# A graph network's first layer by counted cells instead of gathered table rows, with GpSimd's one-hots in the sorting stage

## What was changed

`phase_first` becomes `phase_sort`: no table is gathered, the accumulator has 136 columns (attributes and counts), the layer's own arithmetic (`h`, its transpose, its self terms) leaves the loop, and the two one-hots of each slot are made by GpSimd with two instructions per slot where VectorE had two per group of five. `phase_second` becomes `phase_cells` and runs twice, for layer 0 and layer 1; layer 0 also turns each finished row tile and multiplies it by the self-loop weights of layer 1. The preparing stage no longer makes the table, and turns the embedded state into rows instead; `phase_table`, which makes the table, runs only in the wide program.

```diff
                 phase_prepare(nc, k)
                 renew(nc, k)
-                phase_first(nc, k)
+                phase_sort(nc, k)
                 renew(nc, k)
-                phase_second(nc, k)
+                phase_cells(nc, k, 0)
                 renew(nc, k)
+                phase_cells(nc, k, 1)
+                renew(nc, k)
+            phase_table(nc, k)
+            renew(nc, k)
...
-        rows = sb("rows", [P, SLOTS, GW])
+        rows = sb("rows", [P, SLOTS, AW])
...
         @block.gpsimd
         def _(e):
+            e.iota(grid[:, :], [[1, P]], base=0, channel_multiplier=0, allow_small_or_imprecise_dtypes=True)\
+             .then_inc(grid_made, 1)
+            e.wait_ge(grid_made, 1)
             with e.Fori(0, NT) as t:
+                e.wait_ge(hot_made, t * GROUPS)
+                e.tensor_copy(base[:, :], k.tbase[:, bass.ds(t, 1)]).then_inc(base_made, 1)
+                e.wait_ge(base_made, t + 1)
+                e.tensor_tensor(tile_rows[:, :], grid[:, :], base[:, :].to_broadcast([P, P]), ALU.subtract).then_inc(own_made, 1)
+                e.wait_ge(own_made, t + 1)
                 for g in range(GROUPS):
                     e.wait_ge(rec_in[g], (t + 1) * 16)
                     e.wait_ge(ring, t * GROUPS + (g + 1))
                     e.sem_inc(turn, 1)
                     for j in range(g * PER, (g + 1) * PER):
-                        e.indirect_dma_start(
-                            out=rows[:, j, 0:D], out_offset=None, in_=k.table_d[0],
-                            in_offset=bass.IndirectOffsetOnAxis(ap=recs[:, j, 4:5].bitcast(I32), axis=0),
-                        ).then_inc(gathered[g], 16)
+                        e.tensor_scalar(rows[:, j, D:], k.iota8[:, :], recs[:, j, 3:4], None, ALU.is_equal)
+                        m = e.tensor_scalar(hot[:, j, :], tile_rows[:, :], recs[:, j, 0:1], None, ALU.is_equal)
+                    m.then_inc(hot_made, 1)
...
-            def one_hots(t, g):
-
-                e.wait_ge(rec_in[g], (t + 1) * 16)
-                e.wait_ge(ring, t * GROUPS + (g + 1))
-                s = slice(g * PER, (g + 1) * PER)
-                e.tensor_tensor(hot[:, s, :], repeat(tile_rows, PER), spread(recs[:, s, 0], P), ALU.is_equal)
-                e.tensor_tensor(rows[:, s, 2 * D:], repeat(k.iota8[:, :], PER),
-                                spread(recs[:, s, 3], RELATIONS), ALU.is_equal).then_inc(hot_made, 1)
...
-                e.scalar_tensor_tensor(h[:, :], agg[:, 0:D], norm, k.self_[:, bass.ds(t, 1), :].rearrange("p a f -> p (a f)"),
-                                       ALU.mult, ALU.add)
...
-def phase_second(nc, k):
+def phase_cells(nc, k, l):
...
+                        if first_layer and not first and b == TURN_AT:
+                            turn_h(t - 1)
+                        if first_layer and not first and b == SELF_AT:
+                            self_term(t - 1)
```

More of the change, by code:

```diff
@@ L56 @@
 GW = 2 * D + RELATIONS
+AW = D + RELATIONS
 WC = NT * WIN
@@ L275, in phase_prepare @@
         tiles_made, tiles_out, rows_in = sem("tiles_made"), sem("tiles_out"), sem("rows_in")
-        wr_made, var_made = sem("wr_made"), sem("var_made")
-        ht_ps, ht_sb, t_ps, t_bank = sem("ht_ps"), sem("ht_sb"), sem("t_ps"), sem("t_bank")
-        t_out = [sem(f"t_out{i}") for i in range(TSLOTS)]
+        var_made = sem("var_made")
+        ht_ps, ht_sb, rows_ps, rows_kept = sem("ht_ps"), sem("ht_sb"), sem("rows_ps"), sem("rows_kept")
         block = ctx.enter_context(nc.Block())
@@ L372, in _ @@
                 e.wait_ge(ht_ps, tb + 1)
-                e.wait_ge(t_ps, tb * SEG)
                 e.activation(ht[:, :], ph[:, 0:SW], ACT.Identity, bias=bemb[:, 0:1]).then_inc(ht_sb, 1)
[L377 to L390, removed]
+                e.wait_ge(rows_ps, tb + 1)
+                e.activation(k.x[:, bass.ts(tb, SEG), :].rearrange("p t f -> p (t f)"), prow[:, 0:SW], ACT.Copy)
+                e.activation(k.self_[:, bass.ts(tb, SEG), :].rearrange("p t f -> p (t f)"), pself[:, 0:SW], ACT.Copy)
+                e.drain().then_inc(rows_kept, 1)
         @block.tensor
@@ L403, in _ @@
                 m.then_inc(ht_ps, 1)
+                e.wait_ge(rows_kept, tb)
                 e.wait_ge(ht_sb, tb + 1)
-                e.wait_ge(wr_made, 1)
                 for i in range(SEG):
[L407 to L414, removed]
+                    e.transpose(prow[:, i * P:(i + 1) * P], ht[:, i * P:(i + 1) * P], k.ident[:, :])
+                    m = e.matmul(pself[:, i * P:(i + 1) * P], ht[:, i * P:(i + 1) * P], k.loop[:, 0, :], start=True, stop=True)
+                m.then_inc(rows_ps, 1)
         @block.vector
@@ L572, in phase_first @@
         shotx = sb("shotx", [P, 2, P], F16)
[L573 to L574 removed]
+        last = sb("last", [P, 3])
+        lastr = sb("last_row", [1, 3, P])
         lastv = sb("last_values", [1, 4])
@@ L586, in phase_first @@
         eighths = count_up.rearrange("p (j e) -> p j e", e=RELATIONS)[:, :, 1]
-        tile_rows = count_bank[:, 2 * P:3 * P]
+        grid = sb("grid", [P, P])
+        tile_rows = sb("tile_rows", [P, P])
+        base = sb("base", [P, 1])
         flipped = pm[:, :].bitcast(F16)[:, 0:SW]
@@ L608, in phase_first @@
         last_made, last_ps, scale_made, scale_ps = sem("last_made"), sem("last_ps"), sem("scale_made"), sem("scale_ps")
-        turn, self_out, blank = sem("turn"), sem("self_out"), sem("blank")
+        turn = sem("turn")
+        blank, grid_made, base_made, own_made = sem("blank"), sem("grid_made"), sem("base_made"), sem("own_made")
         turned, by_dst_moved = sem("turned"), sem("by_dst_moved")
@@ L630, in _ @@
                      .then_inc(rec_in[g], 16)
-                    e.dma_start(rows[:, s, D:2 * D],
+                    e.dma_start(rows[:, s, 0:D],
                                 k.ins["edge_attr_128"][bass.ds(c * CHUNK, P * SLOTS), :]
@@ L711, in turn_counts @@
                 e.wait_ge(cnt_moved, t * (len(BLOCKS) * QUARTERS) + blocks_of(g) * QUARTERS)
-                if g == 0:
-                    e.wait_ge(t_sb, t + 1)
-                if g < len(FLIP_AT) or final:
+                if g == 4 and not final:
+                    e.wait_ge(key_out, t * 2 + 4)
+                else:
                     e.wait_ge(by_dst_moved, t * NSEG + g)
[L716 to L721, removed]
                 for i in range(SEG):
@@ L755, in tile @@
                     for j in range(g * PER, (g + 1) * PER):
-                        m = e.matmul(acc[:, 0:GW], hot[:, j, :], rows[:, j, :], start=j == 0, stop=j == SLOTS - 1)
+                        m = e.matmul(acc[:, 0:AW], hot[:, j, :], rows[:, j, :], start=j == 0, stop=j == SLOTS - 1)
                     m.then_inc(ring, 1)
@@ L797, in _ @@
             e.wait_ge(key_out, NT * 2)
-            for i in range(2):
+            for i in range(3):
                 m = e.transpose(sort[0:1, i * P:(i + 1) * P], last[:, i:i + 1], k.ident[:, :])
@@ L838, in tile @@
                     move_turned(t - 1, 4)
[L839 to L843, removed]
                     move_turned(t - 1, 5)
-                e.wait_ge(t_ps, t + 1)
-                e.activation(k.self_[:, bass.ds(t, 1), :], pm[:, P:2 * P], ACT.Copy).then_inc(t_sb, 1)
                 e.wait_ge(acc_free, t + 1)
-                e.dma_start(k.attr_d[:, bass.ds(t * P, P)], agg[:, D:2 * D]).then_inc(attr_out, 16)
+                e.dma_start(k.attr_d[:, bass.ds(t * P, P)], agg[:, 0:D]).then_inc(attr_out, 16)
                 if not first:
@@ L1024, in _, with tile @@
             e.memset(most_left[:, :], 0.0)
-            e.memset(one_row[:, :], 1.0)
+            e.memset(k.one_row[:, :], 1.0)
             e.memset(key_t[:, :, :], 0.0).then_inc(blank, 1)
             e.memset(far[:, :], -FAR).then_inc(blank, 1)
+            state = k.x[:, :, :].rearrange("p t f -> p (t f)")
+            e.tensor_reduce(last[:, 1:2], state, AX.X, ALU.max)
+            e.tensor_reduce(last[:, 2:3], state, AX.X, ALU.min)
             e.wait_ge(ring, GROUPS)
-            def tile(t, first, final):
+            def tile(t, first):
                 if not first:
@@ L1050, in tile @@
                 rows_of_slots(t)
-                if not final:
-                    own_rows(t + 1)
-                    one_hots(t + 1, 0)
-            own_rows(0)
-            one_hots(0, 0)
-            tile(0, True, False)
-            with e.Fori(1, NT - 1) as t:
-                tile(t, False, False)
-            tile(NT - 1, False, True)
+            tile(0, True)
+            with e.Fori(1, NT) as t:
+                tile(t, False)
             take(NT - 1)
@@ L1111, in phase_second @@
         lcur = sb("lcur", [P, 1], I32)
-        h = sb("h", [P, D])
+        hrow = sb("h", [P, D])
+        if first_layer:
+            ht = sb("ht", [P, P])
+            last = sb("last", [P, 1])
+            lastv = sb("last_values", [1, 2])
+            h_made, h_kept, ht_ps, ht_sb = sem("h_made"), sem("h_kept"), sem("ht_ps"), sem("ht_sb")
```

(161 more changed lines are left out.)

91 lines of the change are left out of this document (23 added, 68 removed).

## The computation

```python
h = x @ W_emb + b_emb
norm = _edge_norm(etype, dst, h.dtype)          # one value per destination, from its counts of edge types
for l in range(2):
    W = jnp.einsum('rb,bdf->rdf', w_coe[l], bases[l])
    T = jnp.einsum('nd,rdf->rnf', h, W)
    agg = jax.ops.segment_sum(T[etype, src] * norm, dst, num_segments=N)
    h = agg + h @ self_loop[l]
    h = bn_gamma[l] * (h - bn_mean[l]) * jax.lax.rsqrt(bn_var[l] + BN_EPS) + bn_beta[l]
    h = jax.nn.relu(h)
```

## Where the time went without the edit

| | before |
|---|---|
| time, median of 3 runs | 5462.99 us |
| span of the profiled execution | 6552.0 us |
| TensorE matmul busy | 4572.2 us (70%) |
| VectorE busy | 3824.8 us (58%) |
| ScalarE busy | 2467.8 us (38%) |
| GpSimd busy | 2455.4 us (37%) |

### One profiled run, no edit

How to read it: one execution, slowest core, us unless ns; L and a number is a source line. 1 busy time by engine, 2 the same in 40 slices (tenths; PEclk the granted TensorE clock), 3 DMA queues, 4 the chain that set the end, 5 groups by cost and what they waited for, 6 DMA issues and landing times. The chain is left out here.

```text
span 6552.0 us, 158080 instructions
## 1 busy us (share of the span) xinstructions
PE 4572.2 (70%) x54120; PEld 3412.4 (52%) x54121; DVE 3824.8 (58%) x8449; ACT 2467.8 (38%) x3932; POOL 2455.4 (37%) x2046
## 2 busy tenths in 40 slices
PE   5465666566665565666656499999989566666879
PEld 2244444444444444444444366666655366666768
DVE  4155555545554555555545566666650689999942
ACT  2123333223322323333323366666620355555700
POOL 0444454444544454444544000000000067777700
PEclk8777777777777777777777699999999777888889
DMA  5444444444444444444444422222259333444378
GB/s 196 141 127 142 142 146 144 132 131 132 147 135 135 142 141 141 140 138 147 143 136 140 143 77 79 77 79 76 79 186 300 105 148 148 157 157 157 108 238 282
DMA packets 678650, 935.71 MB, mean 143 GB/s; under 512 B 150867, under 2 KB 573374, under 8 KB 672542
## 3 DMA queue, kind: packets, MB, share of 16 engines
q1 hardware_dynamic: 469222, 545.66, 26.3%
q10 hardware_dynamic: 152888, 273.31, 11.4%
q0 software_dynamic: 56448, 115.72, 7.1%
HBM read 653.23 MB, written 281.17 MB: 143 GB/s over the span
## 5 line engine op out<-in xcount | busy, mean ns | idle before, releaser
L643 POOL DMA_INDIRECT f_rows<-table,f_recs x1715 | 1659.7, 968 | 1868.5 <-DMA f_recs<-edge_records 1209.6
L756 PE MATMUL f_acc<-f_rows,f_hot 128*128 128x264 f32 x3430 | 1126.6, 490 | 111.4 <-issue 62.8
L756 PEld LDWEIGHTS f_acc<-f_rows,f_hot 128*128 128x128 f32 x3430 | 815.4, 247 | 295.4 <-issue 95.0
L2083 PE MATMUL a_psum<-state_and_spare,a_weights 128*128 (+1 forms) x4802 | 662.0, 308 | 290.0 <-POOL a_weights L2033 165.6
L2033 POOL TENSOR_TENSOR a_weights<-a_powers,a_counts 128x896 f32<-128x896 f16 x245 | 730.4, 2988 | 284.6 <-ACT a_powers L2123 263.6
L2083 PEld LDWEIGHTS a_psum<-state_and_spare,a_weights 128*128 128x128 f32 x4802 | 651.8, 224 | 303.7 <-issue 204.7
L1240 ACT ACTIVATE g_grow<-g_gps 128x512 f16<-128x512 f32 x1225 | 667.1, 595 | 343.0 <-PE g_gps L1177 342.5
L816 ACT ACTIVATE f_counts_by_destination<-f_pm 128x896 f16<-128x896 f16 x343 | 314.6, 917 | 1225.7 <-PE f_pm L723 822.6
L1197 PE MATMUL g_zps<-g_ohot,g_grow 32*128 32x256 f16 x19992 | 655.1, 269 | 0.4 <-issue 0.4
L1279 DVE TENSOR_SCALAR g_ohot<-count,slot_target 128x256 f16<-128x256 f16 x2499 | 537.4, 282 | 151.3 <-PE g_zps L1197 151.1
L1021 DVE TENSOR_TENSOR state_and_spare<-f_count_up,f_key 128x2048 f16<-128x2048 f16 x196 | 349.8, 1785 | 455.9 <-PE f_cnt L705 377.1
(11 more groups left out here) (280 smaller groups left out, 6329.3 us busy)
## 6 DMA issues: line engine op xcount, KB each, us to landing
f_rows<-in_edge_attr SPq DMA_DIRECT2D x343, 320.0 KB
g_srow<-slot_sources SPq DMA_DIRECT2D x245, 320.0 KB
counts_by_destination_f<-f_counts_by_destination ACTq DMA_DIRECT2D x343, 224.0 KB
no_edge_penalty<-f_pen ACTq DMA_DIRECT2D x343, 224.0 KB
s_ring<-counts_by_destination_f SPq DMA_DIRECT2D x98, 784.0 KB
a_pen<-no_edge_penalty SPq DMA_DIRECT2D x49, 1568.0 KB, 9.9
a_counts<-counts_by_source_f SPq DMA_DIRECT2D x49, 1568.0 KB, 6.8
e_ring<-counts_by_source_f SPq DMA_DIRECT2D x343, 224.0 KB, 3.7
```

Source lines behind the costliest of these rows:

```text
L643: e.indirect_dma_start(out=rows[:, j, 0:D], out_offset=None, in_=k.table_d[0], in_offset=bass.IndirectOffsetOnAxis(ap=recs[:, j, 4:5].bitc ...
L756: m = e.matmul(acc[:, 0:GW], hot[:, j, :], rows[:, j, :], start=j == 0, stop=j == SLOTS - 1)
L2083: m = e.matmul(psum[:, 4 + i // 3, i % 3 * (D + 4):i % 3 * (D + 4) + D + 1], weights[:, j, i * P:(i + 1) * P], k.msg[:, bass.ds(hb * SEG + ...
```

## Timing with the edit

The edit cost 15.0% of the run time.

The changed kernel takes 6283.77 us, the median of four runs (6278.25 to 6295.63), against 5464.85 us before: 1.150 times as long, 95% interval 1.1484 to 1.1516, or 819 us more. The forecast had the direction, but its 5950 us lay 334 us too low, outside its range.

A forecast was written before the change was run, and what follows sets the result against it. It took the old sorting loop as near GpSimd's gather pace and the new one as limited by VectorE and TensorE in turn. 5463 + 1165 - 75 - 590 = 5963 us; it predicted 5950 us, range 5690 to 6200.

The forecast's parts named there:

- The added pass: Second run of the cell stage: 1115 us as before, plus about 1 us in each of 49 tiles, +1165 us.
- Preparing: Stage before the sorting loop: the 68 us wait for the table and the store of self terms go, -75 us.
- The sorting loop: Loop of 49 tiles without the first layer's gathers: from 49 to 37 us a tile, -590 us.
- The 49: Old sorting loop, us a tile: 2400 us unprofiled, if the profile lengthens only this loop.
- the 37: New sorting loop, us a tile, expected with VectorE and TensorE waiting for each other in turn.
- GpSimd's pace: Old sorting loop: 35 gathers at 0.97 us and 0.3 us of issue make 44 us a tile, near its 49.
- the next limits are VectorE and TensorE: Sorting loop without gathers: VectorE 29 us, TensorE 43 us less some 8; waiting in turn, 37 us a tile.
- The 43: TensorE's work in the old sorting loop, us a tile, at a granted clock of 0.77, before narrower sums.
- GpSimd's one-hots: New sorting loop: GpSimd's 70 small instructions take 16 to 22 us a tile, below VectorE and TensorE.
- The other side: Whole kernel faster: pass 1000 us, old loop 52 us a tile, new loop overlapping at 29, about 5340 us; faster 0.06.
- The assumption that the profile lengthened only the gathering loop: Old sorting loop: 3490 us in the trace, but 5463 - (6552 - 3490) = 2400 us unprofiled.

## Afterwards

### Why the prediction was right in its direction and wrong in its size

The main cause of the loss: the first layer's messages, which the kernel before summed in a loop that had to run anyway, now need a second pass over the cells. With that pass left out the changed kernel took 5132.6 us, so the pass costs 1151 us; the rest of the change gives back only about 330 us, 77 of it before the sorting loop and about 250 in it. The loss of 819 us is the difference.

- *The added pass, forecast at +1165 us.* Right: 1143 us in the trace, 1151 us by the run without it. The stage before had been read at 1115 us with TensorE nearly always busy, and the program has a barrier of all engines between its stages, so a second one adds its whole length.
- *Preparing, forecast at -75 us.* Right: the sorting loop starts at 141 us instead of 218, since VectorE no longer stands 68 us at the barrier until the table is made and written.
- *The sorting loop, forecast at -590 us, 49 us a tile to 37.* Wrong, and this is the step that failed. The 49 was right, but the new loop took 43.9 us a tile and not 37, so it shrank by about 250 us. Two statements behind the 37 missed.
- *GpSimd's pace, 35 gathers in 44 us a tile, as the bound of the old loop.* The sum was near, but it was not the bound: with the gathers left out the kernel before took 5412 us, 55 us less, and 48 us of the 49 stayed. The gathers ran beside a sorting loop that was nearly as slow without them, so taking them away uncovered it at once.
- *"[...] the next limits are VectorE and TensorE", which wait for each other in turn, at 37 us a tile.* VectorE's 29 us came out (29.4). TensorE's part, 43 us less 8 for the narrower sums, was too high: it worked 29.4 us. The 43 had been read in the lengthened profile, at a granted clock of 0.77; without the gathers TensorE worked 35.5 us a tile in the old loop, at 0.91, before any sum was narrowed. So these two do not explain 43.9 us: the third engine was left out. ScalarE, busy only 20 us a tile, moves the transposed rows of one block before the counts of the next, in that order; TensorE has one set of count banks and stood still for it 7.3 us a tile, three times 2.5 us. With nothing changed but ScalarE's order of these two moves, the changed kernel took 6035 us, 249 us less, and the loop ran at 38.9 us a tile. About half of that gain is shorter waiting of TensorE; the other half is shorter busy time, with the granted clock at 0.86 instead of 0.81. With that order the forecast of 5950 would have been missed by 1.4% instead of 5.3%, which is in part luck: the 37 stood 2 us above an expected 35 us of TensorE's work, and that work was 27 us there. What holds the remaining 38.9 us was not tried.
- *GpSimd's one-hots at 16 to 22 us a tile, below both.* Too low, and not below VectorE: GpSimd worked 31.7 us a tile (0.61 and 0.33 us for the two of a slot, 35 slots). It had no effect: with half of these instructions left out the time was the same (6284.9 us). Making them on VectorE instead cost 81 us, so that part of the change is a small gain.
- *The other side, a faster kernel at about 5340 us if the cell pass cost 1000 us and the loop overlapped fully at 29 us.* Neither happened: the pass took 1143 us and the loop 43.9 us a tile. By its own figures, 1000 us for the pass and 52 us a tile falling to 29, that case also sums to 5463 + 1000 - 75 - 1127 = 5261 us and not 5340.
- *The assumption that the profile lengthened only the gathering loop* held: with the gathers left out, the profiled span (5410.4 us) and the time (5412.3 us) of the kernel before agree, where they had been 1089 us apart, the loop's part of the span is 1145 us shorter, and the cell stage's matmuls take 1071 us in both profiles.

How the 250 us of the loop divide, by the runs: about 55 for the gathers, taken from the kernel before, 81 for moving the one-hots off VectorE, undone in the changed kernel, and the remaining 115 or so for the layer's arithmetic, its transposes and the narrower sums together. The last figure is a difference; those three were not tried apart, and in another order the shares could differ.

The Trainium skill, "Perfetto Trace Analysis", in the section on optimization strategy, says to look for gaps that repeat on the engine that should be saturated, which can mean that there is too little SBUF or PSUM for the next tile. The trace of the changed kernel agrees: the gap before the count matmuls comes three times in every tile, 171.0 us in 1000, and what they wait for is the one set of count banks in PSUM. The rule for matmuls in the Trainium skill, "Perfetto Trace Analysis", section "Optimizing Tensor Performance", is to rotate independent groups through different banks. No run here shows what a second set would give: the loop's program has four banks for the counts and four for its other results, and what was tried is the order of emptying the one set, worth 249 us.

### What to carry to other kernels

Before a term is taken off because "engine X needs 44 of 49 us", leave that engine's work out in one run, or ask of the trace what the others would still need with their waits for each other: two bounds of nearly the same size hide one another, and removing one gains only the gap. In a loop where several engines, each running its own program in order, hand blocks around, sum the chain through the least busy engine too: its program order decides when a buffer comes free, and the order of an engine at 48% busy was worth 249 us here. A profile that is longer than the measured time can show an engine's work at another clock too (here 0.824 against 0.893 or more), so compare the clocks before using that work in a sum. Work that rides in the gaps of a loop that must run anyway can be cheap, here about 170 us for the gathers, the layer's arithmetic and the wider sums; given a stage of its own it costs the whole stage, here 1151 us.

### What the runs showed of the hardware

The profile lengthened only the loop with many indirect gathers by GpSimd: 1715 of them went with a span 1089 us above the time, 0.63 us for each, while 98 of them in the cell passes of the changed kernel went with a profiled execution at most 17 us longer than the other three. The mean granted clock of that lengthened profile was 0.824, where seven other executions of the same kernel had 0.893 to 0.900. An instruction of 8 elements on GpSimd took 0.33 us and one of 128 elements 0.61 us, so most of the small one is not its elements; by the starts of consecutive instructions in the timeline the pair takes 0.86 us:

```profile
1526.29 0.30 POOL L634 TENSOR_SCALAR f_rows<-iota,f_recs 128x8 f32<-128x8 f32 x1
1526.57 0.59 POOL L635 TENSOR_SCALAR f_hot<-f_tile_rows,f_recs 128x128 f32<-128x128 f32 x1
1527.15 0.30 POOL L634 TENSOR_SCALAR f_rows<-iota,f_recs 128x8 f32<-128x8 f32 x1
```

VectorE made five such slots in 0.82 + 0.19 us in the kernel before; GpSimd makes them in 4.3 us.
